# Self-attention normalised behind PV with a turned tile of reciprocals, router steps with one SBUF operand each, and a new order on all engines

## The diff under test

- Self-attention. GpSimd's norm_b is gone; the unnormalised exps are turned and go into PV. VectorE takes one reciprocal for a block, each of the 16 sums written 8 times (recip_b), TensorE turns that 128 by 128 tile into PSUM (turn_rec), ScalarE copies it out (copy_recT), and VectorE's copy of the PV result becomes a multiplication by it (copy_oT_b).
- Router. r_mask and r_sofar are made by reductions. The positions matmuls also add each expert's first row (starts_bf), in 16 columns instead of 8; r_row goes away, and r_drop and r_slot become tensor_scalar operations, one for each of the two choices.
- The variances ve_a come from two tensor_scalar operations.
- The lists of calls of GpSimd, ScalarE, VectorE and TensorE are all reordered, and waits that guard PSUM banks follow the new order. Of the filler matmuls, 57 stand in the new list where 60 stood in the old one.

```diff
-            def norm_b(b, r, c):
-                b_rec[c].wait(pool, b, r + 1)
-                nc.gpsimd.tensor_tensor(p_b[:, r, c], p_b[:, r, c], rec_b[:, r, c, :].unsqueeze(2).broadcast_to([P, HC, P]),
-                                        ALU.mult).then_inc(b_norm[c].sem, 1)
-
...
+                b_rec.wait(act, b - 1)
...
+            def copy_recT(b):
+                b_oT.wait(act, b - 1)
+                b_rec_turned.wait(act, b)
+                nc.scalar.copy(recT_b[:], bank_t[1][:, 0:P]).then_inc(b_recT.sem, 1)
...
+                nc.vector.tensor_copy(starts_bf[:], cst[:, C_STARTS:C_STARTS + 2 * NE])
...
-            def recip_b(b, r, c):
-                b_exp[c].wait(dve, b, r + 1)
-                nc.vector.reciprocal(rec_b[:, r, c, :], sum_b[:, r, c, :]).then_inc(b_rec[c].sem, 1)
+            def recip_b(b):
+                b_rec_turned.wait(dve, b - 1)
+                for c in range(2):
+                    b_exp[c].wait(dve, b)
+                nc.vector.reciprocal(rec_b[:], sum_b[:].rearrange("p r c j -> p (r c j)").unsqueeze(2).broadcast_to([P, SH, SD])
+                                     ).then_inc(b_rec.sem, 1)
...
-                nc.vector.scalar_tensor_tensor(out=ve_a[:, b, :], in0=cst[:, C_LNA:C_LNA + 2], scalar=mv_a[:, b, 1:2],
-                                               in1=cst[:, C_LNB:C_LNB + 2], op0=ALU.mult, op1=ALU.add).then_inc(a_var.sem, 1)
+                nc.vector.tensor_scalar(ve_a[:, b, 0:1], mv_a[:, b, 1:2], EPS, None, ALU.add)
+                nc.vector.tensor_scalar(ve_a[:, b, 1:2], mv_a[:, b, 1:2], 1.0 + EPS, EPS * EPS, ALU.mult, ALU.add).then_inc(a_var.sem, 1)
...
-                nc.vector.tensor_copy(oT_b[:], bank_c[:, 0:P]).then_inc(b_oT.sem, 1)
+
+                b_recT.wait(dve, c)
+                nc.vector.tensor_tensor(oT_b[:], bank_c[:, 0:P], recT_b[:], ALU.mult).then_inc(b_oT.sem, 1)
...
-                nc.vector.tensor_tensor(r_mask[:, c, :], r_mk[:, 0, :], r_mk[:, 1, :], ALU.add).then_inc(choice_ready.sem, 1)
+                nc.vector.tensor_reduce(r_mask[:, c, :], r_mk[:].rearrange("p k e -> p e k"), AX.X, ALU.max).then_inc(choice_ready.sem, 1)
                 if c < LAST:
 
                     choice_ready.wait(dve, c)
-                    if c == 0:
-                        nc.vector.tensor_copy(r_sofar[:, c, :], r_mask[:, c, :]).then_inc(sofar_ready.sem, 1)
-                    else:
-                        sofar_ready.wait(dve, c - 1)
-                        nc.vector.tensor_tensor(r_sofar[:, c, :], r_sofar[:, c - 1, :], r_mask[:, c, :], ALU.add).then_inc(sofar_ready.sem, 1)
+                    with nc.allow_low_precision(reason="counts up to 7 are exact"):
+                        nc.vector.tensor_reduce(r_sofar[:, c, :], r_mask[:, 0:c + 1, :].rearrange("p b e -> p e b"), AX.X,
+                                                ALU.add).then_inc(sofar_ready.sem, 1)
 
...
-                    nc.vector.tensor_tensor(r_pm[:], r_mk[:], bank_c[:, 0:NE].unsqueeze(1).broadcast_to([P, TOPK, NE]),
-                                            ALU.mult).then_inc(picked.sem, 1)
+                    both = bank_c[:, 0:2 * NE].rearrange("p (v e) -> p v e", v=2)
+                    nc.vector.tensor_tensor(r_pm[:], r_mk[:].unsqueeze(2).broadcast_to([P, TOPK, 2, NE]),
+                                            both.unsqueeze(1).broadcast_to([P, TOPK, 2, NE]), ALU.mult).then_inc(picked.sem, 1)
...
-                nc.vector.tensor_reduce(r_pos[:, c, :], r_pm[:], AX.X, ALU.add).then_inc(pos_ready.sem, 1)
+                nc.vector.tensor_reduce(r_pos[:, c, :, :], r_pm[:], AX.X, ALU.add).then_inc(pos_ready.sem, 1)
                 pos_ready.wait(dve, c)
-                nc.vector.scalar_tensor_tensor(out=r_row[:], in0=r_idx[:, 0:TOPK], scalar=float(CAP), in1=r_pos[:, c, :],
-                                               op0=ALU.mult, op1=ALU.add)
-                nc.vector.scalar_tensor_tensor(out=r_drop[:], in0=r_pos[:, c, :], scalar=float(CAP),
-                                               in1=trash[:, c, :], op0=ALU.is_gt, op1=ALU.mult).then_inc(rows_ready.sem, 1)
+
+                for k in range(TOPK):
+                    last = nc.vector.tensor_scalar(r_drop[:, k:k + 1], r_pos[:, c, k, 0:1], float(CAP), trash[:, c, k:k + 1],
+                                                   ALU.is_gt, ALU.mult)
+                last.then_inc(rows_ready.sem, 1)
                 rows_ready.wait(dve, c)
-
-                nc.vector.tensor_tensor(r_slot[:, c, :], r_row[:], r_drop[:], ALU.max).then_inc(slots_ready.sem, 1)
+                for k in range(TOPK):
+                    last = nc.vector.tensor_scalar(r_slot[:, c, k:k + 1], r_pos[:, c, k, 1:2], r_drop[:, k:k + 1], None, ALU.max)
+                last.then_inc(slots_ready.sem, 1)
 
...
-                b_norm[c].wait(pe, b, r + 1)
+                b_exp[c].wait(pe, b, r + 1)
...
+            def turn_rec(b):
+                if b in (2, 5):
+                    a_pT[1].wait(pe, b + 2, 2)
+                elif b == 1:
+                    a_pT[1].wait(pe, b + 3, 1)
+                elif b == 6:
+                    b_pT[1].wait(pe, b, 1)
+                else:
+                    b_pT[1].wait(pe, b, 2)
+                b_rec.wait(pe, b)
+                nc.tensor.transpose(bank_t[1][:, 0:P], rec_b[:].rearrange("p h d -> p (h d)"), ident).then_inc(b_rec_turned.sem, 1)
...
+                both = bank_c[:, 0:2 * NE]
+                nc.tensor.matmul(both, ones_bf[:], starts_bf[:], start=True, stop=False)
                 if c > 0:
                     sofar_ready.wait(pe, c - 1)
-                    nc.tensor.matmul(bank_c[:, 0:NE], ones_bf[:], r_sofar[:, c - 1, :], start=True, stop=False)
+                    nc.tensor.matmul(both, ones_bf[:], r_sofar[:, c - 1, :].unsqueeze(1).broadcast_to([P, 2, NE]), start=False, stop=False)
                 choice_ready.wait(pe, c)
-                nc.tensor.matmul(bank_c[:, 0:NE], tri_bf[:], r_mask[:, c, :], start=(c == 0), stop=True).then_inc(pos_made.sem, 1)
+                nc.tensor.matmul(both, tri_bf[:], r_mask[:, c, :].unsqueeze(1).broadcast_to([P, 2, NE]), start=False, stop=True).then_inc(pos_made.sem, 1)
 
...
@@ order on PE, before: the end of self-attention @@
-            keep_busy(3, bank_b[0], b_max[0], 6, 1); pv_b(6); keep_busy(2, bank_b[0], b_max[0], 6, 1); output_b(6)
-            keep_busy(2, bank_b[0], b_max[0], 6, 1); positions(5); keep_busy(2, bank_b[0], b_max[0], 6, 1); turn_h2(6)
-            keep_busy(2, bank_b[0], b_max[0], 6, 1); logits(6); scores_b(7)
-            keep_busy(3, bank_o, rope_done, 7); positions(6); keep_busy(27, bank_o, rope_done, 7); turn_b(7, 0, 1)
-            turn_b(7, 0, 0); project_v(7); keep_busy(2, bank_o, rope_done, 7); turn_b(7, 1, 1)
-            keep_busy(1, bank_b[1], b_max[1], 7, 1); turn_x(0); turn_b(7, 1, 0)
-            keep_busy(1, bank_b[1], b_max[1], 7, 1); hidden(0); turn_x(1); pv_b(7); hidden(1); output_b(7); turn_x(2)
...
@@ order on PE, after: the same stretch @@
+            keep_busy(2, bank_b[0], b_max[0], 6, 1); turn_h(7); keep_busy(2, bank_b[0], b_max[0], 6, 1); project_qk(7)
+            output_b(6); keep_busy(3, bank_b[0], b_max[0], 6, 1); positions(5)
+            keep_busy(1, bank_b[0], b_max[0], 6, 1); turn_h2(6); keep_busy(3, bank_b[0], b_max[0], 6, 1); logits(6)
+            scores_b(7); keep_busy(3, bank_t[0], b_pT[0], 6, 2); positions(6)
+            keep_busy(3, bank_t[0], b_pT[0], 6, 2); project_v(7)
+            keep_busy(4, bank_t[0], b_pT[0], 6, 2); turn_b(7, 0, 1)
+            keep_busy(4, bank_o, rope_done, 7); turn_b(7, 0, 0); keep_busy(10, bank_o, rope_done, 7); turn_b(7, 1, 1)
+            turn_b(7, 1, 0); keep_busy(3, bank_o, rope_done, 7); pv_b(7); turn_x(0); turn_rec(7)
+            keep_busy(2, bank_b[1], b_max[1], 7, 1); hidden(0); turn_x(1); output_b(7)
...
@@ order on ACT, after: the last block @@
+            exps_b(7, 1, 1); copy_pT_b(7, 0, 1); copy_pT_b(7, 0, 0); copy_pT_b(7, 1, 1); copy_pT_b(7, 1, 0)
+            exp_gates(); copy_recT(7); gelu(0); gelu(1); gelu(2); gelu(3); gelu(4); gelu(5); gelu(6); gelu(7)
```

More of the change, by code:

```diff
@@ L41 @@
 C_TRASH = C_IOTA + 2 * NE
[L42 to L45, removed]
+C_FREE = C_TRASH + 2 * NB
+C_STARTS = C_FREE + QR
+NCONST = C_STARTS + 2 * NE
 S_GATE, S_BO, S_COLS = 0, 2, 2 + P
@@ L146, in build @@
         v_pad = sb("v_pad", [P, SH, HC * SD])
-        nmax_b, sum_b, rec_b = (sb(n, [P, 2, 2, HC]) for n in ("nmax_b", "sum_b", "rec_b"))
+        nmax_b, sum_b = (sb(n, [P, 2, 2, HC]) for n in ("nmax_b", "sum_b"))
+        rec_b, recT_b = sb("rec_b", [P, SH, SD]), sb("recT_b", [P, P])
         p_b, pT_b = sb("p_b", [P, 2, 2, HC, P]), sb("pT_b", [P, 2, 2, HC, P])
@@ L156, in build @@
         r_idx = sb("r_idx", [P, 8], U32)
-        r_mk, r_pm = sb("r_mk", [P, TOPK, NE]), sb("r_pm", [P, TOPK, NE])
-        r_row, r_drop = sb("r_row", [P, TOPK]), sb("r_drop", [P, TOPK])
+        r_mk, r_pm = sb("r_mk", [P, TOPK, NE]), sb("r_pm", [P, TOPK, 2, NE])
```

(174 more changed lines are left out.)

369 lines of the change are left out of this document (171 added, 198 removed).

## What the kernel has to compute

```python
x = x + tanh(g_xattn[0]) * xattn(layernorm(x), ctx, ctx, Wq, Wk, Wv, Wo, bo, mask)
x = x + tanh(g_ffn[0]) * block_forward(layernorm(x), ...)

# block_forward
h = layernorm(x, ln1_g, ln1_b)
qkv = (h @ Wqkv).reshape(Bb, Tt, H, 3 * hd)
...
q, k = (rope(q), rope(k))
scores = jnp.einsum('bqhd,bkhd->bhqk', q, k) / math.sqrt(hd)
scores = jnp.where(causal, scores, -1000000000.0)
probs = jax.nn.softmax(scores, axis=-1)
attn = jnp.einsum('bhqk,bkhd->bqhd', probs, v).reshape(Bb, Tt, d) @ Wproj
x = x + attn
flat = layernorm(x, ln2_g, ln2_b).reshape(-1, d)
gates = jax.nn.softmax(flat @ Wgate, -1)
_, top_inds = jax.lax.top_k(gates, TOPK)
mask = jnp.zeros((N, E), dtype=bool).at[jnp.arange(N)[:, None], top_inds].set(True)
pos = jnp.cumsum(mask.astype(jnp.int32), axis=0) * mask - 1
keep = (pos < capacity) & mask
...
hmid = gelu(einsum('ecd,edf->ecf', exp_in, W1) + b1[:, None, :])
exp_out = einsum('ecf,efd->ecd', hmid, W2) + b2[:, None, :]
...
return x + moe
```

## The kernel as it stood

| | before |
|---|---|
| device time, median of 3 | 248.14 us (248.09 to 248.26) |
| profiled execution: time, span | 249.54 us, 247.7 us |
| TensorE busy | 229.6 us (93%), 2064 matmuls |
| VectorE busy | 165.1 us (67%), 912 instructions |
| ScalarE busy | 172.2 us (70%), 677 instructions |
| GpSimd busy | 155.1 us (63%), 180 instructions |
| mean granted TensorE clock | 0.986 |

### Profiler output for the unedited kernel

How to read it: one execution, slowest core, us unless ns; L and a number is a source line. 1 busy time by engine, 2 the same in 40 slices (tenths; PEclk the granted TensorE clock), 3 DMA queues, 4 the chain that set the end, 5 groups by cost and what they waited for, 6 DMA issues and landing times.

```text
span 247.7 us, 6638 instructions
## 1 busy us (share of the span) xinstructions
PE 229.6 (93%) x2064; PEld 183.5 (74%) x2064; DVE 165.1 (67%) x912; ACT 172.2 (70%) x677; POOL 155.1 (63%) x180
## 2 busy tenths in 40 slices
PE   7597999999999999999998798989899799999994
PEld 2566779977878888877977676657533589999983
DVE  1256776758686888768888978898867245243346
ACT  2329975989999799989899399738507763454542
POOL 4264352753946968948899677987787603676500
PEclk9979999999999999999999799999999999999999
DMA  5950999000000000000000000000001600011152
GB/s 169 321 196 4 311 349 415 33 1 4 0 3 3 3 1 4 0 3 1 4 0 24 1 25 0 0 24 25 1 25 44 171 3 11 32 34 42 56 148 87
DMA packets 12307, 15.97 MB, mean 64 GB/s; under 512 B 1296, under 2 KB 9232, under 8 KB 12144
## 3 DMA queue, kind: packets, MB, share of 16 engines
q1 hardware_dynamic: 10304, 12.02, 14.2%
q0 software_dynamic: 960, 1.98, 2.2%
q10 hardware_dynamic: 1008, 1.56, 1.9%
HBM read 10.94 MB, written 4.60 MB: 63 GB/s over the span
## 4 chain that ended last, share of the span: by engine, by line
PE 71%; DVE 12%; ACT 7%; issue 4%; DMA 3%; POOL 1%; SPq 0%; DVEq 0%; ACTq 0%; POOLq 0%
PE bank L1027 8%; PE bank L980 6%; PE bank L1350 6%; PE bank L1365 6%; PE bank L960 6%; PE bank L935 5%; PE bank L1114 5%; PE bank L1186 5%; PE bank L1152 5%; PE bank L1172 5%; ACT p_b L472 3%; PE bank L1075 3%; DMA wk_sb<-in_Wk 3%; ACT p_a L464 2%; PE bank L1213 2%
## 5 line engine op out<-in xcount | busy, mean ns | idle before, releaser
L472 ACT ACTIVATE p_b<-sm_b,nmax_b 128x128 f32<-128x128 f32 x128 | 49.5, 393 | 13.8 <-DVE nmax_b L594 13.8
L329 POOL TENSOR_TENSOR p_a<-p_a,rec_a 128x512 f32<-128x512 f32 x32 | 33.4, 1056 | 31.3 <-DVE rec_a L601 31.2
L464 ACT ACTIVATE p_a<-sm_a,nmax_a 128x128 f32<-128x128 f32 x128 | 49.6, 393 | 1.0 <-DVE nmax_a L585 0.5
L334 POOL TENSOR_TENSOR p_b<-p_b,rec_b 128x512 f32<-128x512 f32 x32 | 32.9, 1040 | 7.2 <-DVE rec_b L605 7.1
L585 DVE CUSTOM_DVE_ANT_0 sm_a<-bank,mask_all 128x128 f32<-128x128 f32 x128 | 28.8, 286 | 9.9 <-PE bank L1027 9.2
L594 DVE CUSTOM_DVE_ANT_0 sm_b<-bank,causal_bf 128x128 f32<-128x128 f32 x128 | 28.6, 286 | 4.0 <-PE bank L1075 3.9
L479 ACT COPY pT_b<-bank 128x512 f32<-128x512 f32 x32 | 18.2, 583 | 10.2 <-PE bank L1152 10.2
L610 DVE COPY pT_a<-bank 128x512 f32<-128x512 f32 x32 | 21.4, 683 | 5.4 <-PE bank L1114 4.9
L472 ACT ACTIVATION_READ_ACCUMULATOR p_b<-sm_b,nmax_b 128x1 f32 x128 | 24.6, 192 | 0.0
L464 ACT ACTIVATION_READ_ACCUMULATOR p_a<-sm_a,nmax_a 128x1 f32 x128 | 24.5, 191 | 0.0
L495 ACT ACTIVATE hid<-bank,small_sb 128x256 f32<-128x256 f32 x32 | 13.0, 472 | 14.0 <-PE bank L1350 10.9
(11 more groups left out here) (147 smaller groups left out, 526.8 us busy)
## 6 DMA issues: line engine op xcount, KB each, us to landing
w_sb<-in_W SPq DMA_DIRECT2D x8, 512.0 KB, 7.8
queue_in<-blank SPq DMA_DIRECT2D x1, 1032.0 KB, 5.4
blank<-queue_in SPq DMA_DIRECT2D x8, 129.0 KB, 2.4
results<-blank SPq DMA_DIRECT2D x1, 1024.0 KB, 8.0
wq_sb<-in_Wq ACTq DMA_DIRECT2D x2, 256.0 KB, 4.8
wk_sb<-in_Wk SPq DMA_DIRECT2D x2, 256.0 KB, 7.2
wv_sb<-in_Wv SPq DMA_DIRECT2D x1, 512.0 KB, 9.7
wo_sb<-in_Wo SPq DMA_DIRECT2D x1, 512.0 KB, 10.1
```

What stands on the lines that cost most here:

```text
L329: nc.gpsimd.tensor_tensor(p_a[:, r, c], p_a[:, r, c], rec_a[:, r, c, :].unsqueeze(2).broadcast_to([P, HC, P]), ALU.mult).then_inc(a_norm[c ...
L334: nc.gpsimd.tensor_tensor(p_b[:, r, c], p_b[:, r, c], rec_b[:, r, c, :].unsqueeze(2).broadcast_to([P, HC, P]), ALU.mult).then_inc(b_norm[c ...
L464: last = nc.scalar.activation(p_a[:, r, c, j, :], sm_a[:, r, c, j, :], ACT.Exp, scale=-1.0, bias=nmax_a[:, r, c, j:j + 1], accum_out=sum_a ...
L472: last = nc.scalar.activation(p_b[:, r, c, j, :], sm_b[:, r, c, j, :], ACT.Exp, scale=-1.0, bias=nmax_b[:, r, c, j:j + 1], accum_out=sum_b ...
```

## On the chip

| | before | after |
|---|---|---|
| device time, median of 4 | 248.12 us (247.76 to 248.26) | 244.29 us (244.18 to 244.82) |
| profiled execution: time, span | 249.54 us, 247.7 us | 244.82 us, 242.6 us |
| TensorE busy, matmuls | 229.6 us, 2064 | 229.0 us, 2077 |
| VectorE busy | 165.1 us | 159.0 us |
| ScalarE busy | 172.2 us | 173.1 us |

What follows compares the result with a forecast made beforehand. It took TensorE as full up to 125 us and waiting some 23 us from 125 to 200 us, fed by VectorE and GpSimd. 2.05 + 1.7 + 1.3 - 1.3 = 3.75 us, so 248.14 becomes 244.4 us, between 240.8 and 247.8.

Steps and rivals of the forecast that it cites:

- Norms that delay turns or scatters earlier, 1.3 us: Between 125 and 200 us: norms on GpSimd that delay turns or scatters, reordered, were estimated to give 1.3 us.
- Two norms end the last block's softmax, 2.05 us: Last block's self-attention softmax: two GpSimd norms at its end were said to lie on the path, a gain of 2.05 us.
- r_row, 1.7 us: Router on VectorE: r_row, on the path with 1.09 and 0.60 us, goes; successors read one SBUF tensor: 1.7 us less.
- Costs, 1.3 us: Added transposes and wider position matmuls where TensorE is full, about 1 us, and copies on ScalarE, another 0.3 us.
- The stated way to a slower kernel: Reciprocals and exps waiting in the new order open gaps of some 5 us in the first half: 249.5 us; slower: 0.12.

## Afterwards

### Why the prediction was right, and where its sum was not

The forecast was 244.4 us, the measured time 244.29. That the two agree to 0.1 us is luck: of the four terms behind the sum one named the right cause and was far too small, and two stood in the wrong place.

- **The main cause.** GpSimd is rid of 33 us of multiplications, 16 of them in the stretch from 125 to 200 us where the other engines feed TensorE, and the lists of calls are fitted to that. TensorE was busy there for 70.98 instead of 67.47 of 75 us, with equal fillers. Putting as much work back on GpSimd in the changed kernel, with a result that nobody waits for, took the time from 244.29 to 251.73 us (0.9839 to 1.0147 of the kernel before). The loss lies after 140 us, where the extra work waited for nothing itself: it kept GpSimd busy for 23.18 of 25 us from 150 to 175 us instead of 18.04, small steps of layer normalisation and the scatters queued behind it, and TensorE lost 3.55 us of busy time there.
- **The order belongs to it.** With the new arithmetic in the old order, a first placement of the new calls took 255.34 us and a better one 246.69; with the old normalisation in the new order the one placement tried took 265.23 us. In the old order the new arithmetic gains 1.6 us (ratio 0.9944, 0.9907 to 0.9981), and the new order brings that to 3.8 (0.9839, 0.9805 to 0.9873), so 2.2 to 2.6 us (1.05% of the kernel before) came only with the new order. That the missing norms gain anything in the old order isn't shown: the router steps alone took 247.41 us beside 248.33. Which of the exchanged calls count was not tried.
- **"Norms that delay turns or scatters earlier, 1.3 us".** Right cause, the smallest of the three gains in the sum, and called an estimate. It was nearly the whole gain: the last block starts its exps 6.9 us earlier in the profiles, and the block before it 6.8. The step that was mis-sized was to price GpSimd by the waits that a chain shows. In the kernel before, GpSimd had only 1% of the chain, but was busy for 21.32 of the 25 us from 150 to 175 us.
- **"Two norms end the last block's softmax, 2.05 us".** The rows were on the chain, but the norms mostly ran beside ScalarE's exps and copies. That stretch became 1.3 us shorter, from 10.25 to 8.96 us, and the start of the first expert matmul after it 2.1 us later, because the new list puts the last PV ahead. Nothing of this term is seen at the end.
- **"r_row, 1.7 us".** The two long executions were waits on GpSimd, but not on the norms that the change removes: the one of 1.09 us ended at 161.78 us, with a multiplication of cross-attention (161.76), the one of 0.60 at 178.64, with the addition of the rotary step (178.62), and both of these stay. The term also counts all of the two executions, though a free one takes 0.16. With the router steps alone the kernel took 247.41 us beside 248.33, not clear of nothing, though at equal granted clock 2.2 us less; so in the old order the term may be about right. In the changed kernel it is not seen: with the old router steps there it took 244.73 us, and its r_row averaged 232 ns instead of 440. What the router steps gain alone does not add to what the new order gains, and the sum added them.
- **Costs, 1.3 us.** TensorE's busy time is 229.6 us before and 229.0 after, but the first holds some 3 us at half clock that the second lacks. Their surplus is 1.7 us (an estimate: 5 us from 138 to 143 us at a granted clock of 0.66), so the added work is about 1.1 us, near the 1 us forecast. The forecast put no price on VectorE's reciprocal of 128 by 128, 0.95 us for each block and 2.6 us more in all than the small ones. The stated way to a slower kernel, reciprocals and copies that hold up a full engine, is real in the old order, and its time of 249.5 was too kind there: with the copy right behind the block's last PSUM copy ScalarE waited 12.6 us, and the kernel took 255.34 us. In the new order it did not come: from 25 to 125 us TensorE was busy for 99.05 us, and 99.21 before.

The 3.75 us claimed for r_row and the last norms, where little of it is seen, and the undersized middle cancelled. The clock was no term at all: the forecast read 67.47 us of busy time as work, and 1.7 of them came from the stretch at half clock; at full clock the gain is some 3.1 us and not 3.8.

How VectorE waits on GpSimd is seen in the kernel before; its long r_mk was on the chain, ahead of the 2.04 us for which TensorE stood still:

```profile
133.56 2.71 DVE L717 TENSOR_TENSOR r_mk<-cst,r_idx 128x16 f32<-128x16 f32 x1
```

and GpSimd meanwhile (its timeline):

```profile
133.21 0.96 POOL L385 DMA_INDIRECT queue_in<-h2s,r_slot  x1 [0.30 <-issue]
134.19 2.04 POOL L334 TENSOR_TENSOR p_b<-p_b,rec_b 128x512 f32<-128x512 f32 x2
```

r_mk normally takes 0.17 us. Here it ends at 136.27 us, with the second of two norms, at 136.23. The Trainium skill, page "SBUF — State Buffer", section "Who interferes with whom", says that a VectorE instruction with two SBUF inputs contends with a GpSimd instruction that reads SBUF, and that one with at most one SBUF input outside the two-port modes does not contend. The trace agrees for r_mk, r_row and the new router steps, of which no group averages over 0.21 us in any run. The same section says that the port pair is an exclusive lock, held by whoever issues first; here r_mk's record begins 0.63 us before the first norm, and still it lasts until both are over, so what held it at first isn't shown.

Giving the router steps one SBUF input took their waits away wherever it was tried, and r_mk, which was left as it was, shows what the rest does. It fell from 577 to 193 ns in the changed kernel. Neither GpSimd's load nor the order does that alone: with 123 us of load and the old order r_mk averaged 328 to 449 ns in three runs; with 155 us and the new order it averaged 448 ns where the load was the old norms and 266 where it was the extra work.

### What to carry to other kernels

An engine with no place on the chain can still set the pace, through work queued behind it, and now and then by holding another engine's operation: judge it by its busy share in the stretch that has slack, and try it by adding idle work to it. In a kernel whose engines work from fixed lists, price a change of arithmetic only together with the places of its new calls; one short copy placed where it must wait cost more than twice what the whole change gained. When a long execution on the chain is a wait, ask what it waited for, and what else removes it, before its removal is counted. Compare two profiles at equal granted clock, or say what the difference is.

### What the runs showed of the hardware

- A reciprocal on VectorE takes 0.168 us for 4 elements a partition and 0.951 us for 128 (16 sums, each read 8 times), 6.3 ns for each element between the two (0.783 us by 124), while a product of 128 by 128 from PSUM took 0.288 us.
- A VectorE operation of 0.17 us was held for 2.71 us, until two GpSimd multiplications that ran back to back were over: it did not get in between them.
- A stretch at half clock shows in a busy time as work: between two profiles of nearly the same program it made 1.7 us. Executions of the kernel before with a mean granted clock of 0.992 to 0.993 took 1.0 us more on average than those with 0.998 or more (248.3 and 247.3 us).
